# Two softmax attentions of a four-layer tower, by pairs of images on two partition halves

### Which function is being tuned?

```python
def _L1_attn_ref(x, ...):                 # 8 heads of 32
    q, k, v = x @ Wq + bq, x @ Wk + bk, x @ Wv + bv     # split into heads
    attn = softmax(einsum('bhqd,bhkd->bhqk', q, k) / sqrt(32))
    v1 = concatenate([v[:, :4], v[:, :4]], axis=1)
    v2 = concatenate([v[:, 4:], v[:, 4:]], axis=1)
    lam = exp(sum(lambda_q1 * lambda_k1)) - exp(sum(lambda_q2 * lambda_k2)) + 0.8
    out = attn @ v1 - lam * (attn @ v2)
    return 0.2 * layernorm(out) @ Wo + bo               # with weight and bias ln_w, ln_b

def _L3_attn_ref(x, ...):                 # 16 heads of 16, causal
    Q, K, V = x @ Wq, x @ Wk, x @ Wv
    scores = einsum('bhqd,bhkd->bhqk', Q, K) * 0.25
    scores = where(causal_mask, -1e6, scores)
    attn = einsum('bhqk,bhkd->bhqd', softmax(scores), V)
    # reshaped to (b, s, 256) without moving the heads back behind the tokens
    return attn.reshape(b, s, 256) @ Wo + bo
```

### Which lines change?

Layers 1 and 3 go by eight pairs of images. The first image of a pair stands on partitions 0 to 37, the second on 64 to 101, and the scores of a head are taken against the 38 keys of its own image, so only the causal mask of layer 3 is left. Two heads of 64 columns each are turned at once, so the turned probabilities of even heads stand in the lower half and those of odd heads in the upper. Scores, values and the product of the two are made by tiles on row and column parts of the array. One or two constant products stand before each turn; those after the products are gone. The causal mask is 38 columns wide, VectorE handles all four banks in one instruction, and the output of layer 1 is normalised and turned by pairs.

```diff
+        PAIRS, PT2 = IMAGES // 2, 2 * SEQ
+        ROWS2 = 64 + SEQ
+
+        def pair_tok(p):
+            return slice(p * PT2, (p + 1) * PT2)
+
+        def image_rows(s):
+            return slice(64 * s, 64 * s + SEQ)
...
+            return [(ROWS2, p * PT2) for p in range(PAIRS)] if s in GROUPED else [(rows_of(g), g * P) for g in range(NT)]
...
+        OP = RO[:, :, :, :].rearrange("p a g n -> p (a g n)")[:, 0:PAIRS * D].rearrange("p (g n) -> p g n", g=PAIRS)
+        PARTS = 2
+
+        def scores_of(p, heads):
+            o = p % 3 * 16 * 64
+            return arena2[0:ROWS2, o:o + heads * 64].rearrange("p (h n) -> p h n", n=64)
+
+        def key_scores(p, heads):
+            return scores_of(p, heads)[:, :, 0:SEQ]
+
+        def best_of(p, heads):
+            return r_mx[0:ROWS2, p % 3, 0:heads]
+
+        def turned_p(p, heads):
+            o = 2 * C * SLOTS + p % 2 * 8 * PT2
+            return arena[:, o:o + heads // 2 * PT2].rearrange("p (t i n) -> p t i n", i=2, n=SEQ)
+
+        def values_of(p, each, hd):
+            o, n = 2 * C * SLOTS + 2 * 8 * PT2, 2 * each * (hd + 1)
+            return arena[:, o + p * n:o + (p + 1) * n].rearrange("p (i m d) -> p i m d", i=2, d=hd + 1)
+
+        def v_tensor(pe, s, layer, hd):
+            w = a_w(layer, 2).rearrange("p k (m a d) -> p k m a d", a=2, d=hd)
+            for p in range(PAIRS):
+                if p >= 2:
+                    pe.wait_ge(sem(s + "v_out"), p - 1)
+                for i in range(2):
+                    at = (2 * p + i) * SEQ
+                    for k in range(C):
+                        for a in range(2):
+                            last = pe.matmul(bank[6 + p % 2][image_rows(a), i * P:(i + 1) * P], XT[:, k, at:at + SEQ],
+                                             w[:, k, :, a, :], start=(k == 0), stop=(k == C - 1))
+                last.then_inc(sem(s + "v"), 1)
+
+        def v_vector(v, s, each, hd):
+            for p in range(PAIRS):
+                v.wait_ge(sem(s + "v"), p + 1)
+                v.tensor_copy(values_of(p, each, hd)[0:ROWS2, :, :, 0:hd],
+                              bank[6 + p % 2][0:ROWS2, 0:2 * P].rearrange("p (i m d) -> p i m d", i=2, d=hd))\
+                    .then_inc(sem(s + "v_out"), 1)
...
+        def unused_rows(v, s, heads, hd):
+
+            v.wait_ge(sem(s + "v_out"), PAIRS)
+            v.memset(banks[32:64, 6:8, 0:heads // 2 * (hd + 1)], 1.0).then_inc(sem(s + "v_ones"), 1)
+
+        def score_tensor(pe, s, p, heads):
+            if p == 0:
                 pe.wait_ge(*nth(s, "qk_out", 8))
+            elif heads == 16:
+                pe.wait_ge(*nth(s, "masked", p))
             else:
-                pe.wait_ge(*nth(s, "masked", g))
+                pe.wait_ge(*nth(s, "shifted", p))
+            n = heads // 8
             for j in (0, 4, 1, 5, 2, 6, 3, 7):
-                c, at = j // 4, slice(j % 4 * 32, j % 4 * 32 + 32)
-                n = heads // 8
-                keys = KM[at, c, :, tok(g)] if n == 2 else KT[at, c, tok(g)]
-
-                last = pe.matmul(bank[j % 4][0:toks, c * n * toks:(c + 1) * n * toks], QT[at, c, tok(g)], keys,
-                                 start=True, stop=True)
+                for i in range(2):
+                    c, at = j // 4, slice(j % 4 * 32, j % 4 * 32 + 32)
+                    t = slice((2 * p + i) * SEQ, (2 * p + i + 1) * SEQ)
+                    keys = KM[at, c, :, t] if n == 2 else KT[at, c, t]
+                    last = pe.matmul(bank[j % 4][image_rows(i), c * n * SEQ:(c + 1) * n * SEQ], QT[at, c, t], keys,
+                                     start=True, stop=True)
             last.then_inc(sem("score"), 1)
...
+        def score_vector(v, s, p, heads):
+            S, mx = key_scores(p, heads), best_of(p, heads)
+            v.wait_ge(*nth(s, "score", p + 1))
+            if p >= 3:
+                v.wait_ge(*nth(s, "pT", (p - 2) * PARTS))
+            src = banks[0:ROWS2, 0:4, 0:heads // 4 * SEQ].rearrange("p r (c n) -> p r c n", n=SEQ)
+            if heads == 16:
+                v.tensor_tensor(S.rearrange("p (r c) n -> p r c n", r=4), src,
+                                causal[0:ROWS2, :].unsqueeze(1).unsqueeze(1).to_broadcast([ROWS2, 4, 4, SEQ]), ALU.add)\
+                    .then_inc(sem("masked"), 1)
+                v.wait_ge(*nth(s, "masked", p + 1))
+                vchain.link(v, v.tensor_reduce(mx, S, AX, ALU.max))
+                v.tensor_tensor(S, S, mx.unsqueeze(2).to_broadcast([ROWS2, heads, SEQ]), ALU.subtract)\
+                    .then_inc(sem("shifted"), 1)
+            else:
+                vchain.link(v, v.tensor_reduce(mx.rearrange("p (r c) -> p r c", r=4), src, AX, ALU.max))
+                v.tensor_tensor(S.rearrange("p (c r) n -> p r c n", r=4), src,
+                                mx.rearrange("p (r c) -> p r c", r=4).unsqueeze(3).to_broadcast([ROWS2, 4, 2, SEQ]),
+                                ALU.subtract).then_inc(sem("shifted"), 1)
+
+        def exp_scalar(a, s, p, heads, scale):
+            S, n = key_scores(p, heads), heads // PARTS
+            a.wait_ge(*nth(s, "shifted", p + 1))
+            for j in range(PARTS):
                 a.activation(S[:, j * n:(j + 1) * n], S[:, j * n:(j + 1) * n], ACT.Exp, scale=scale)\
                     .then_inc(sem("exp"), 1)
...
-        def turn_p_tensor(pe, s, g, heads, j):
-
-            toks = width(g)
-            S = scores_of(g, heads).rearrange("p (h n) -> p h n", h=heads)
-            n = g * (heads // 4) + j
-            pe.wait_ge(*nth(s, "exp", n + 1))
-            if n >= 2:
-                pe.wait_ge(*nth(s, "pT_out", n - 1))
-            for h in range(4):
-                last = pe.transpose(bank[4 + j % 2][0:toks, h * toks:(h + 1) * toks], S[:, 4 * j + h, :],
-                                    ident[0:toks, 0:toks])
+            for p in range(1, PAIRS):
+                turned_scalar(a, s, p, heads)
+                if p + 1 < PAIRS:
+                    exp_scalar(a, s, p + 1, heads, scale)
+
+        def turn_p_tensor(pe, s, p, heads, j):
+
+            n, done = heads // 2 // PARTS, p * PARTS + j
+            S = scores_of(p, heads).rearrange("p (t a) n -> p t (a n)", a=2)
+            pe.wait_ge(*nth(s, "exp", done + 1))
+            if p:
+                pe.wait_ge(*nth(s, "pT_out", done - 1))
+            keep_busy(pe, 4 + j, 1 if heads == 8 else 2)
+            for t in range(n):
+                last = pe.transpose(bank[4 + j][:, t * P:t * P + ROWS2], S[:, j * n + t, :], ident[0:ROWS2, 0:ROWS2])
             last.then_inc(sem("pT"), 1)
 
-        def pv_tensor(pe, s, g, heads, hd, shared, j):
-            toks = width(g)
-            PT = turned_p(g, heads)
+        def pv_tensor(pe, s, p, heads, hd, j):
+            n = heads // 2 // PARTS
+            PT, VP = turned_p(p, heads), values_of(p, 8 if heads == 16 else 2, hd)
             if j == 0:
-                if g == 0:
-                    pe.wait_ge(sem(s + "v_out"), G)
-                    pe.wait_ge(sem(s + "v_ones"), 1)
+                if p == 0:
+                    pe.wait_ge(sem(s + "v_out"), PAIRS)
+                    pe.wait_ge(sem(s + "v_ones"), 2)
                 else:
-                    pe.wait_ge(*nth(s, "o", g))
-            pe.wait_ge(*nth(s, "pT_out", g * (heads // 4) + j + 1))
-            n = hd + 1
-            for h in range(4 * j, 4 * j + 4):
-                hv = h % shared
-                last = pe.matmul(bank[6][0:toks, h * n:(h + 1) * n], PT[:, h, :], V[0:toks, g, hv * n:(hv + 1) * n],
-                                 start=True, stop=True)
-            if j == heads // 4 - 1:
+                    pe.wait_ge(*nth(s, "o", p))
+            pe.wait_ge(*nth(s, "pT_out", p * PARTS + j + 1))
+            for t in range(j * n, (j + 1) * n):
+                m, value = (4 * (t % 2) + t // 2,) * 2 if heads == 16 else (t, t % 2)
+                for a in range(2):
+                    for i in range(2):
+                        last = pe.matmul(bank[6 + a][image_rows(i), m * (hd + 1):(m + 1) * (hd + 1)],
+                                         PT[image_rows(a), t, i, :], VP[image_rows(a), i, value, :], start=True, stop=True)
+            if j == PARTS - 1:
                 last.then_inc(sem("pv"), 1)
 
-        def softmax_tensor(pe, s, heads, hd, shared):
+        def softmax_tensor(pe, s, heads, hd):
 
             score_tensor(pe, s, 0, heads)
-            pe.wait_ge(sem(s + "v_out"), G)
-            keep_busy(pe, 7, 10)
+            pe.wait_ge(sem(s + "v_out"), PAIRS)
+            keep_busy(pe, 5, heads // 2)
             score_tensor(pe, s, 1, heads)
-            keep_busy(pe, 7, 14)
-            for j in range(heads // 4):
+            keep_busy(pe, 5, heads // 2)
+            for j in range(PARTS):
                 turn_p_tensor(pe, s, 0, heads, j)
-                keep_busy(pe, 7, 2)
-            for g in range(G):
-                if g + 2 < G:
-                    score_tensor(pe, s, g + 2, heads)
```

(182 more changed lines are left out.)

57 lines of the change are left out of this document (11 added, 46 removed).

### What did one profiled run look like?

The page is one execution under the profiler, slowest core; times in us unless marked ns, Lnnn a source line. Parts: engine busy times, 40 slices in busy tenths (PEclk is TensorE's granted clock), DMA queues, the critical chain, the costliest instruction groups (busy, mean ns, idle before and its releaser), DMA issues.

```text
span 1017.7 us, 20092 instructions
## 1 busy us (share of the span) xinstructions
PE 956.6 (94%) x8084; PEld 814.4 (80%) x8084; DVE 504.9 (50%) x1264; ACT 454.7 (45%) x991; POOL 79.6 (8%) x120
## 2 busy tenths in 40 slices
PE   8888699999999989999999999999889989998997
PEld 6577496799999856599999999957689965855886
DVE  2489555211111138555555554547679856806212
ACT  0399472111111223467777666731256634512331
POOL 5200100223222110000000000010000010000000
PEclk9979999999999999999999999998899999969999
DMA  8000400688898400502222210000202000132572
GB/s 310 4 3 5 197 38 26 243 320 310 322 323 307 114 25 1 207 1 84 83 85 83 82 60 25 1 1 14 113 32 101 19 1 1 23 81 113 178 263 82
DMA packets 30587, 108.87 MB, mean 107 GB/s; under 512 B 12618, under 2 KB 19816, under 8 KB 24412
## 3 DMA queue, kind: packets, MB, share of 16 engines
q1 hardware_dynamic: 27240, 103.24, 28.0%
q0 software_dynamic: 3264, 4.46, 2.1%
HBM read 101.88 MB, written 5.80 MB: 106 GB/s over the span
## 4 chain that ended last, share of the span: by engine, by line
PE 77%; DVE 14%; issue 3%; ACT 3%; DMA 2%; POOL 0%; DVEq 0%; SPq 0%; ACTq 0%
PE banks L857 13%; PE banks L843 12%; PE banks L1504 10%; PE banks L1516 5%; PE banks L1055 4%; PE banks L301 4%; PE banks L350 3%; PE banks L1739 3%; PE banks L1753 3%; PE banks L1072 2%; PE banks L532 2%; DVE hT L662 2%; PE banks L405 2%; PE banks L737 1%; PE banks L1856 1%
## 5 line engine op out<-in xcount | busy, mean ns | idle before, releaser
L857 PE MATMUL banks<-parts 128*128 128x256 f32 (+1 forms) x1080 | 140.3, 282 | 0.0
L301 PE MATMUL banks<-busy_x,busy_w 128*128 128x512 bf16 x500 | 134.4, 400 | 0.1
L843 PE MATMUL banks<-parts 128*128 128x304 f32 x864 | 133.8, 304 | 0.8 <-DVE parts L336 0.7
L857 PEld LDWEIGHTS banks<-parts 128*128 128x128 f32 (+1 forms) x1080 | 132.7, 184 | 1.2 <-DVE parts L948 0.7
L843 PEld LDWEIGHTS banks<-parts 128*128 128x128 f32 x864 | 124.0, 190 | 1.7 <-issue 1.2
L1504 PE MATMUL banks<-RO,arena 128*128 128x128 f32 x952 | 111.5, 275 | 0.0
L948 DVE TENSOR_TENSOR parts<-feat,parts 128x304 fp32r<-128x304 f32 x144 | 67.8, 474 | 86.5 <-ACT parts L905 86.5
L1504 PEld LDWEIGHTS banks<-RO,arena 128*128 128x128 f32 x952 | 110.1, 192 | 0.8
L1582 DVE TENSOR_TENSOR hT<-banks,RO 128x512 f32<-128x512 f32 (+1 forms) x34 | 21.2, 624 | 142.7 <-ACT RO L1550 142.7
L904 ACT ACTIVATE feat<-banks,arena 128x304 f32<-128x304 f32 x144 | 74.0, 514 | 35.0 <-PE banks L843 34.9
L301 PEld LDWEIGHTS banks<-busy_x,busy_w 128*128 128x128 bf16 x500 | 49.7, 107 | 44.8 <-issue 6.6
(11 more groups left out here) (297 smaller groups left out, 1477.9 us busy)
## 6 DMA issues: line engine op xcount, KB each, us to landing
arena<-ffn_dram SPq DMA_DIRECT2D x17, 1792.0 KB, 7.4
arena<-ffn_dram SPq DMA_DIRECT2D x8, 2052.0 KB, 8.7
arena<-ffn_dram SPq DMA_DIRECT2D x17, 896.0 KB
arena<-ffn_dram SPq DMA_DIRECT2D x8, 1028.0 KB, 5.3
arena<-ffn_dram SPq DMA_DIRECT2D x8, 1024.0 KB, 5.3
arena<-ffn_dram SPq DMA_DIRECT2D x8, 770.0 KB, 4.4
wA<-attn_dram SPq DMA_DIRECT2D x4, 1024.0 KB, 8.6
arena<-patches_dram SPq DMA_DIRECT2D x6, 432.0 KB, 6.2
```

Of the source, the lines that this page charges most:

```text
L301: pe.matmul(bank[b][:, :], busy_w[:, :], busy_x[:, :], start=True, stop=True)
L843: last = pe.matmul(bank[2 * (k % 2) + half][:, 0:HT], w[:, k % 2, c, :], xx[:, c, x], start=(c == 0 and n == 0), stop=(c == C - 1 and n == 2))
L857: last = pe.matmul(y_bank(g), hid[:, k % 2, tile(g)], w[:, k % 2, :], start=(f == 0 and g % 2 == 0 and p == 0), stop=(f == nf - 1 and p == 2),
```

### What were the times without the change?

| | us |
|---|---|
| time, median of 3 runs | 1025.89 (1023.47 to 1026.69) |
| the profiled execution | 1019.7 |
| its span | 1017.7 |
| PE busy in the span | 956.6 (94%) |
| DVE busy | 504.9 (50%) |
| ACT busy | 454.7 (45%) |
| mean granted TensorE clock | 0.968 |
| attention products of layer 1 (from the first score product to the last product with the values) | 383.7 to 414.0 |
| the same of layer 3 | 849.2 to 907.3 |

### What was expected?

The prediction took TensorE to bound layer 3 and VectorE to pace layer 1. About 17 us gained in layer 3 and 9 in layer 1, less 5.5 given back, made about 21 us less: 1004 us, range 993 to 1016.

### Faster or slower?

New time over old: 0.9693, so faster.

| | before | after |
|---|---|---|
| time, median | 1024.68 us (4 runs) | 992.71 us (987.12 to 998.1, 4 runs) |
| the profiled execution, its span | 1019.7, 1017.7 us | 989.55, 987.8 us |
| PE, DVE, ACT busy | 956.6, 504.9, 454.7 us | 918.5, 485.1, 442.7 us |
| mean granted TensorE clock | 0.968 | 0.976 |

The ratio of the times is 0.9693, with a 95% interval of 0.9623 to 0.9764. The forecast was 1004 us and 993 to 1016: the direction held, and the gain, 32 us by the medians, is half as large again as the 21 us of the sum. PE, DVE and ACT are TensorE, VectorE and ScalarE; PEclk is TensorE's granted clock as a share of 2.4 GHz.

A forecast was written before the change was run, and what follows sets the result against it.

The forecast's parts named there:

- the 21 us of the sum: Layers 1 and 3: about 26 us gained in the two attentions less 5.5 us given back, about 21 us less.
- TensorE is the limit in layer 3, VectorE in layer 1: Kernel before: TensorE busy 40.45 of 41 us in layer 3, VectorE 13.53 of 14 us in layer 1.
- One pair of layer 3 takes 4.0 us, so TensorE stays the limit: Layer 3 after the change: TensorE needs 4.0 us a pair, waits included, VectorE 3.1; eight pairs make 32 us.
- Six groups took about 44 us: Layer 3 before the change: about 44 us for six groups, set against 32 us for eight pairs.
- a little more: Addition to the sum, unsized: a further gain if the constant products hold TensorE's clock, 0.85 in layer 3 before.
- The shorter start gives 4 to 5 us: Layer 3's start, where one group's passes cost 6 us before the first turn: 4 to 5 us gained.
- Layer 1: 2.1 us a pair, 9 us gained: Layer 1's pairs, limited by the loop of turn, copy and exponential: 2.1 us each, about 9 us gained.
- Given back: 1.5 us a layer for the value products, 1.5 for eight pairs to normalise and turn, 1 for two more stores: Costs in layers 1 and 3: 128 value-product records, eight pairs instead of six groups, stores after the last pair; 5.5 us.
- The way to the other side: the small tiles let the clock fall, 1040 us: Both attentions: TensorE at 1.2 GHz throughout costs some 40 us, ending near 1040 us; slower was given 0.04.

### Why the direction was right and the gain too small

The forecast was 1004 us from about 1025, and 992.7 was measured, just below the range of 993 to 1016. (The measured ratio of 0.9693 on the 1025.9 us from which the forecast started gives 994.4, just inside it.) The direction was right; two terms of layer 3 were mis-sized by 12 us together.

**The cause.** Layer 3's attention gives 25.4 of the 32 us. Before the change TensorE set its pace, at 7.34 us for three images. The change gives TensorE less to do for an image: 1.6 us instead of 2.4. The probabilities times values, as products of 38 rows by 38 columns on quarters of the array, fell from 0.96 to 0.41 us an image; the constants fell from 0.59 to 0.44, the scores from 0.35 to 0.27, the turns from 0.52 to 0.45. For the pace this had to go together with VectorE's passes, from 2.35 to 1.5 us an image, since VectorE stood only 0.3 us a group behind. Done singly the two parts show this: with VectorE's maximum and subtraction narrowed in the old kernel, the pace stayed at 7.34 us and layer 3 lost 3.2 us of 80.0; with VectorE's old work per image put back in the new kernel, layer 3's turns and products took 37.2 us, against 49.6 before the change and 25.5 after, and VectorE set a pace of 2.31 us an image where the clock was full, hardly better than the 2.45 before the change. In the tail, from the last score product on, VectorE has only the last group's or pair's passes left and TensorE's work counts most: 22.3 us for seven images before the change, 8.0 for six after, and 9.7 for six with VectorE's old work put back. About 6 of the 22.3 are the clock's, by an estimate from the traces: the last 12.1 us ran at 1.2 GHz with TensorE busy throughout. No run changed the clock there alone. That the products with the values are the largest part is read from the traces; they were not put back by themselves.

**TensorE is the limit in layer 3, VectorE in layer 1.** Right for the kernel before in layer 3, as the narrowed passes showed. For layer 1 it was a reading of busy shares, and it was not tested.

**One pair of layer 3 takes 4.0 us, so TensorE stays the limit.** This is the step that was mis-sized. The pair took 3.13 to 3.22 us. Of the terms, the turns were set at 1.1 and took 0.90, the products with the values were set at 1.1 and took 0.82, the scores 0.6 and 0.54, the constants 0.9 and 0.88, and the 0.3 for waits hardly occurred. Eight pairs were to take 32 us and took 25.5, which is 6.5 of the missing gain. With TensorE down to 3.14 us, VectorE's 3.04 is a limit beside it: one more VectorE pass of 0.79 us lengthened the eight pairs by 3.6 us, four constants more a pair (0.86 us) lengthened them by 6.0.

**Six groups took about 44 us.** They took 49.6 from first turn to last product, and this is the other 5.6 us that the sum missed. The sum was six times 7.34 us, the pace in the middle of the stage. Left out were the first group's turns and constants ahead of that pace (3.7 us), TensorE's wait of 1.57 us for the exponential of the second group, and the 1.2 GHz from about 895 us on (about 6 us, the estimate above), where four heads took 2.88 us instead of 1.55; against them stands that the last group has one image, though it still paid for eight constants. The changed kernel ran at full clock there. The prediction mentioned the clock as "a little more".

**The shorter start gives 4 to 5 us.** 3.3 us in each layer (8.3 to 5.0 and 6.8 to 3.5).

**Layer 1: 2.1 us a pair, 9 us gained.** 1.95 us a pair; 7.5 us on the turns and products and 3.3 on the start, less 1.8 for the value products and 1.9 for the longer normalisation: 7.0 net, where the terms named gave 6. What limits layer 1 after the change was not tested.

**Given back: 1.5 us a layer for the value products, 1.5 for eight pairs to normalise and turn, 1 for two more stores.** 1.8 and 1.7, 1.9, and 0.2. One cost was not foreseen. The last rows of layer 3 come back from DRAM after the constants placed to cover the wait have run out: TensorE idles 2.67 us, and the output projection behind it takes 6.20 us, at a granted clock of 0.72, where it took 4.51 at 1.00. The timeline of the changed kernel:

```profile
883.01 0.39 PE L320 MATMUL banks<-ident,X 96*128 96x96 f32 x2 [2.67 <-DMA X<-heads_by_image]
883.23 6.20 PE L395 MATMUL banks<-wA,feat 128*128 128x256 f32 x20
```

With no constants before the turns the same wait was 0.96 us and the projection took 4.51 again.

**The way to the other side: the small tiles let the clock fall, 1040 us.** It did not happen: the granted clock was 1.00 in both stretches. The constants in front of each turn kept it there: without them it was 0.62 in layer 1 and 0.63 in layer 3. But the price forecast for a fall was far too high. Without the constants the kernel took 988.9 us against 992.7, no measurable difference: the turns and products took 1.5 and 1.7 us more in the two layers, as most of what the slower TensorE cost was saved in constants, and the projection behind layer 3 took 1.7 less. In the old kernel the same removal cost 12 us: there a group went from 7.34 to 10.79 us at 1.2 GHz, here a pair from 3.15 to 3.81.

### What carries over to other kernels?

Before costing a change to one engine, add up the other engine's instructions for one turn of the loop: when two stand within a few per cent, cutting one hardly moves the pace (7.34 us stayed 7.34 with VectorE's cut alone, 2.45 us an image became 2.31 with TensorE's), and cutting both gave 1.6. A stage's head and tail are priced apart from its pace: here the tail, where VectorE had little work left, fell from 22.3 to 8.0 us. Products that use a small part of the array's rows and columns are priced from a row of the same form, by the difference of the starts, not by the length of one record. Products placed only to hold the clock should be tried again after every change of the loop: here they were worth 12 us in the old form and nothing in the new.

### What did the runs show of the hardware?

- Sixteen products of 38 rows by 38 columns, spread over four quarters of the array, took 0.41 us (32 records), while each record lasted 0.19 us: by these lengths some fourteen lay over each other. Eight records of 114 by 114 took 0.72 us. The Trainium skill, page "TensorEngine Tiling (Array Packing)", section "Tiling Modes", says that tiles work independently of each other and lists four for the 64x64 mode; the traces agree that they overlap, with 13 ns from record to record against 90. That is a factor of seven, more than four tiles alone would give, and no run here separates what the smaller weights add to it.
- The constant products of 512 columns stood 0.22 us apart at full clock and 0.43 at 1.2 GHz (two in 0.44 and in 0.85 us). The Trainium skill, page "TensorE: Matmul & The Clock Gate", section "Wait — 56ns, not 53.3ns?", gives 215.7 and 426.7 ns for this width; the traces agree.
- The clock fell with unchanged constants when TensorE waited more for the other engines: with two further VectorE passes a pair in layer 3, TensorE waited up to 1.78 us before a turn, and the granted clock of the stretch went from 1.00 to 0.72. With one further pass, and waits of 0.65 to 1.1 us, it stayed at 1.00.
